# Third product of a chain: eight full passes, or Strassen's seven products over four couples of row tiles

**Trace summary.** The page is one execution under the profiler, slowest core; times in us unless marked ns, Lnnn a source line. Parts: engine busy times, 40 slices in busy tenths (PEclk is TensorE's granted clock), DMA queues, the critical chain, the costliest instruction groups (busy, mean ns, idle before and its releaser), DMA issues.

```text
span 603.8 us, 9210 instructions
## 1 busy us (share of the span) xinstructions
PE 597.7 (99%) x3233; PEld 534.6 (89%) x3233; DVE 392.1 (65%) x720; ACT 212.5 (35%) x396; POOL 80.5 (13%) x111
## 2 busy tenths in 40 slices
PE   8999999999999999999999999999999999999998
PEld 7999999899999999888888788788888888888887
DVE  3589998999989839200003598958383838384744
ACT  4434233346233119211111278533232323333321
POOL 2101010023000000000000005040404040403120
PEclk9999999999999999999999999999999999999999
DMA  9963220362000030200001110131212122221201
GB/s 265 253 188 92 88 71 1 43 199 90 1 1 1 1 36 1 45 1 0 0 0 35 35 36 1 37 104 53 87 52 87 55 84 62 77 77 62 99 7 71
DMA packets 57824, 37.69 MB, mean 62 GB/s; under 512 B 26684, under 2 KB 51516, under 8 KB 57796
## 3 DMA queue, kind: packets, MB, share of 16 engines
q1 hardware_dynamic: 57796, 37.31, 22.2%
HBM read 28.91 MB, written 8.39 MB: 62 GB/s over the span
## 4 chain that ended last, share of the span: by engine, by line
PE 90%; DVE 7%; ACT 2%; DMA 1%; issue 0%; POOL 0%; POOLq 0%
PE acc L1428 48%; PE acc L1568 29%; PE acc L1589 4%; PE aux L1415 2%; DVE q L1052 2%; PE acc L1591 2%; DVE qtmp L1051 1%; PE acc L1597 1%; PE acc L1598 1%; PE aux L1506 1%; DVE w_lo L956 1%; PE acc L1415 1%; DMA g<-in_L_cond_W_dram 1%; DVE a_t L1054 0%; DVE a_t L1058 0%
## 5 line engine op out<-in xcount | busy, mean ns | idle before, releaser
L1428 PE MATMUL acc<-hg_hi,w_hi 128*128 128x352 f32 (+2 forms) x384 | 87.4, 335 | 0.9 <-DVE w_lo L956 0.9
L1428 PE MATMUL acc<-hg_lo,w_hi 128*128 128x352 f32 (+2 forms) x384 | 86.0, 331 | 0.0
L1428 PE MATMUL acc<-hg_hi,w_lo 128*128 128x352 f32 (+2 forms) x384 | 85.8, 331 | 0.0
L1428 PEld LDWEIGHTS acc<-hg_hi,w_hi 128*128 128x128 f32 x384 | 66.3, 188 | 2.4 <-DVE w_lo L956 1.5
L1428 PEld LDWEIGHTS acc<-hg_hi,w_lo 128*128 128x128 f32 x384 | 67.3, 188 | 0.0
L1428 PEld LDWEIGHTS acc<-hg_lo,w_hi 128*128 128x128 f32 x384 | 67.3, 188 | 0.0
L956 DVE TENSOR_TENSOR w_lo<-a_t,w_hi 128x1024 fp32r<-128x1024 f32 (+2 forms) x9 | 9.9, 1105 | 82.1 <-ACT w_hi L611 82.1
L1052 DVE TENSOR_TENSOR q<-q,qtmp 128x1024 f32<-128x1024 f32 x48 | 59.5, 1240 | 1.6
L1201 DVE TENSOR_TENSOR left_lo<-xr,left_hi 128x512 fp32r<-128x512 f32 x64 | 44.0, 696 | 16.6 <-ACT left_hi L776 14.9
L547 POOL TENSOR_TENSOR xr<-xr 128x512 f32<-128x512 f32 x28 | 35.7, 1296 | 130.0 <-DVE left_lo L1201 128.8
L776 ACT CAST left_hi<-xr 128x512 fp32r<-128x512 f32 x64 | 39.5, 621 | 38.3 <-DVE xr L1195 29.2
(11 more groups left out here) (214 smaller groups left out, 1033.5 us busy)
## 6 DMA issues: line engine op xcount, KB each, us to landing
x_st<-in_x_dram SPq DMA_DIRECT2D x64, 128.0 KB, 2.9
out_dram<-part SPq DMA_DIRECT2D x31, 256.0 KB, 2.8
g<-in_L_cond_W_dram SPq DMA_DIRECT2D x8, 512.0 KB, 7.2
w_st<-in_L_cond_W_dram SPq DMA_DIRECT2D x8, 512.0 KB, 5.2
a_t<-in_L_cond_weight_dram SPq DMA_DIRECT2D x8, 512.0 KB, 6.0
w_raw<-in_L_cond_weight_dram SPq DMA_DIRECT2D x8, 512.0 KB, 4.2
a_raw<-in_L_cond_lora_A_dram SPq DMA_DIRECT2D x5, 128.0 KB, 3.4
a_raw<-in_L_cond_lora_A_dram SPq DMA_DIRECT2D x20, 32.0 KB, 2.0
```

Of the source, the lines that this page charges most:

```text
L1428: last = pe.matmul(acc[0:a.shape[-1], slot, bank * BANK:bank * BANK + c1 - c0], a[:, k, :], b[:, k, c0:c1], start=(at == 0 and n == 0), st ...
```

**Timings so far.**

| | before |
|---|---|
| median of three runs | 605.95 us (605.82 to 606.03) |
| the profiled execution's own time | 605.57 us |
| its span in the profile | 603.8 us |
| PE busy | 597.7 us, 99% of the span |
| DVE busy | 392.1 us, 65% |
| ACT busy | 212.5 us, 35% |
| POOL busy | 80.5 us, 13% |
| granted TensorE clock | 0.999 |

**Task.**

```python
x = x + L0(x)   # x W0^T + 0.5 (x A0[lab0]) B0^T      A0, B0 of rank 32, lab0 and lab2 one label a batch
x = x + L1(x)   # x Weff^T, Weff quantised from W1 by a codebook, with a rank-64 delta
x = x + L2(x)   # x W2^T + 0.5 (x A2[lab2]) B2^T
x = x + L3(x)   # x W3^T + 2 * (top-2 gated experts: (x A3^T, 8 experts of rank 16) B3^T)
```

**Patch.** Stage 2 makes C from G's four 512 x 512 blocks. Row tile p of the upper half and tile 4+p of the lower half are a couple, p = 0 to 3, and for each couple seven products of 4 k tiles and 512 columns (M1 to M7) stand where eight block products stood. POOL makes the sums of the left blocks (S1 to S4, D22), DVE those of the right blocks (T1 to T4); ACT and DVE make their high and low parts, ACT copies partial results out of PSUM and DVE adds them. The 296 extra columns are still made in full for each row tile (E1, E2), and the rank-32 part goes in as V1a, V1b and V2, three pieces of 512, 296 and 512 columns. The sums of C's blocks for the first pair (T1, T2 on DVE, T3, T4 on POOL) and the parts of them are made as the blocks come. A's blocks are no longer split as whole row tiles, b3, a0 and the first x are loaded later, and many buffers have another place. The diff, cut to its core:

```diff
+    C_STEPS = (each("M1", "E1a", "M2", "E1b", "E2a", "E2b") + (("V1a", 0), ("V1b", 0)) + by_turns("M6", "M7") + (("V2", 0),)
+               + by_turns("M5", "M3") + each("M4"))
+    C_LEFT = each("A11", "A12", "A21", "A22") + by_turns("S2", "S3") + by_turns("S1", "S4") + each("D22")
+    C_LAST_USE = {"A11": "E1a", "A12": "E1b", "A21": "E2a", "A22": "E2b", "S2": "M6", "S3": "M7", "S1": "M5", "S4": "M3",
+                  "D22": "M4"}
+    C_SUMS = each("S1", "S3", "S2", "S4") + each("D22")
+    C_T_SUMS = each("T1", "T2", "T3", "T4")
+    C_COPIED = (each("M1", "E1", "E2") + (("V1a", 0), ("V1b", 0)) + by_turns("U2", "U3") + (("V2", 0),) + each("C21"))
+    C_ADDED = each("C11") + (("V1a", 0), ("V1b", 0), ("V2", 0)) + by_turns("C22", "C12")
+    C_RIGHT = each("T2") + each("T3") + each("B22") + each("T1") + each("T4")
+    C_TABLES = (("m", 0), ("m", 1), ("m", 2), ("m", 3), ("m", 4), ("g", 0), ("a", 0), ("g", 1), ("a", 1), ("m", 5), ("g", 2),
+                ("a", 2), ("g", 3), ("a", 3), ("m", 6), ("g", 4), ("a", 4), ("g", 5), ("a", 5), ("g", 6), ("a", 6), ("g", 7),
+                ("a", 7), ("m", 7))
...
+        ub = g_lo[:, :, D:D + 4 * R]
...
+        C_X, C_Z = (3, 4, 0, 1), (2, 5, 6, 7)
+        C_E1, C_M2, C_E2 = (5, 2, 7, 6), (6, 5, 2, 7), (7, 6, 5, 2)
+        C_V = {"V1a": 5, "V1b": 6, "V2": 5}
+        C_V_COLS = {"V1a": (0, HD), "V1b": (D, C_ALL), "V2": (HD, D)}
...
+        def c_raw(name, p):
+            m, ks = {"A11": (p, FIRST), "S2": (p, FIRST), "A12": (p, SECOND), "S4": (p, SECOND),
+                     "A21": (HALF + p, FIRST), "S3": (HALF + p, FIRST), "D22": (HALF + p, FIRST),
+                     "A22": (HALF + p, SECOND), "S1": (HALF + p, SECOND)}[name]
+            return a_block(m, ks)
+        def c_left(name, p):
+            slot = C_LEFT.index((name, p)) % 4
+            return ring_hi[:, slot], ring_lo[:, slot]
...
+            for p in range(HALF):
+                pool.wait_ge(c_split, nth(C_LEFT, "A22", p))
+                c_left_sum("S1", "A21", "A22", p, ALU.add)
+                c_left_sum("S3", "A11", "A21", p, ALU.subtract)
+                pool.wait_ge(c_sum, nth(C_SUMS, "S1", p))
+                c_left_sum("S2", "S1", "A11", p, ALU.subtract)
+                pool.wait_ge(c_sum, nth(C_SUMS, "S2", p))
+                c_left_sum("S4", "A12", "S2", p, ALU.subtract)
...
-            def out_c(m, slot):
-                act.copy(cm[:, m, :], acc[:, slot, 0:D]).then_inc(acc_part, 1)
-                act.copy(ce[:, m, :], acc[:, slot, 2 * BANK:2 * BANK + C_W]).then_inc(acc_free, 1)
...
+            def c_left_high(name, p):
+                at = C_LEFT.index((name, p))
+                if at >= 4:
+                    before, q_ = C_LEFT[at - 4]
+                    act.wait_ge(c_step, nth(C_STEPS, C_LAST_USE[before], q_))
+                if name[0] != "A":
+                    act.wait_ge(c_sum, nth(C_SUMS, name, p))
+                act.copy(quartered(c_left(name, p)[0]), c_raw(name, p)).then_inc(c_hd, 1)
...
+            for p in range(HALF):
+                c_copy(c12[:, p], C_X[p], "M1", p, "M1")
+                next_left_high(4 * p + 4)
+                if p == 0:
+                    act.wait_ge(table_split, len(C_TABLES))
+                    act.mul(ub[:, :, 0:R], a_t[:, :, D:C_A], 0.5).then_inc(u_hd, 1)
+                    act.mul(ub[:, FIRST, 2 * R:3 * R], a_t[:, FIRST, D:C_A], -0.5).then_inc(u_hd, 1)
+                    act.wait_ge(u_sum, 1)
+                    act.mul(ub[:, SECOND, 2 * R:3 * R], a_t[:, SECOND, D:C_A], 0.5).then_inc(u_hd, 1)
+                elif p == 1:
+                    c_right_high("T2", 0)
+                elif p == 2:
+                    c_right_high("T2", 1)
+                    c_right_high("T2", 2)
+                else:
+                    c_right_high("T2", 3)
+                    for k in range(HALF):
+                        c_right_high("T3", k)
+                next_left_high(4 * p + 5)
+                c_copy(ce[:, p, :], C_E1[p], "E1", p, "E1b", slice(0, C_W))
+                next_left_high(4 * p + 6)
+                next_left_high(4 * p + 7)
+                c_copy(ce[:, HALF + p, :], C_E2[p], "E2", p, "E2b", slice(0, C_W))
...
+            def copy_x(name, p):
+                if name == "M6":
+                    act.wait_ge(c_added, nth(C_ADDED, "C11", p))
+                c_copy({"M6": c12, "M7": c21}[name][:, p], C_X[p], name, p, name)
+            BETWEEN = ((("B22", 3), ("T1", 0)), (("T1", 1), ("T1", 2)), (("T1", 3), ("T4", 0)), (("T4", 1), ("T4", 2)),
+                       (("T4", 3),), (), (), ())
+            for n, (name, p) in enumerate(by_turns("M6", "M7")):
+                copy_x(name, p)
+                next_left_high(20 + n)
+                for op, k in BETWEEN[n]:
+                    c_right_high(op, k)
+            copy_low_rank("V2")
...
+            def copy_c21(p):
+                act.wait_ge(c_added, nth(C_ADDED, "C22", p))
+                c_copy(c21[:, p], C_X[p], "C21", p, "M4")
...
+            def c_right_sums(k):
+                add_or_take(ct1[:, k], c_block("B12", k), c_block("B11", k), ALU.subtract, c_t_sum)
+                dve.wait_ge(c_t_sum, nth(C_T_SUMS, "T1", k))
+                add_or_take(ct2[:, k], c_block("B22", k), ct1[:, k], ALU.subtract, c_t_sum)
+                add_or_take(c_block("T3", k), c_block("B22", k), c_block("B12", k), ALU.subtract, c_t_sum)
+                dve.wait_ge(c_t_sum, nth(C_T_SUMS, "T2", k))
+                add_or_take(ct4[:, k], c_block("B21", k), ct2[:, k], ALU.subtract, c_t_sum)
...
+            def c_finish(name, p):
+                if name == "M5":
+                    c_add("C22", p, c22, C_Z[p], "M5", "U3")
+                else:
+                    c_add("C12", p, c12, C_Z[p], "M3", "U2")
+            def first_sums(k):
+                dve.wait_ge(c_added, nth(C_ADDED, "C12", k))
+                add_or_take(t1[:, k], c12[:, k], c11[:, k], ALU.subtract, t_sum)
                 dve.wait_ge(t_sum, sum_count("T1", k))
                 add_or_take(t2[:, k], operand("B22", k), t1[:, k], ALU.subtract, t_sum)
...
+            for n, (name, p) in enumerate(by_turns("M5", "M3")):
+                if n < 7:
+                    c_finish(name, p)
+                c_left_low(28 + n)
+                if n == 1:
+                    for half in range(2):
+                        dve.wait_ge(b3_hd, half + 1)
+                        cols = slice(half * HD, (half + 1) * HD)
+                        dve.tensor_tensor(b3_lo[:, cols], b3_f[:, cols], b3_hi[half][:].bitcast(F32),
+                                          ALU.subtract).then_inc(b3_done, 1)
+                if n == 3:
+                    x_turn(0, 0)
+                if n == 7:
+                    c_finish(name, p)
+                if name == "M3":
+                    if p == 2:
+                        dve.wait_ge(b3_t, 1)
+                    first_sums(p)
+                if n == 6:
+                    x_turn(0, 1)
...
-            one_pass(2, 2 * KT + 1, 2 * KT)
...
-            with pe.Fori(0, KT // 2 - 1) as i:
-                for h in range(2):
-                    m = i * 2 + h
-                    pe.wait_ge(w_split, m + 2 * KT + 3)
-                    pe.wait_ge(acc_free, m + 2 * KT + 3)
-                    for k in range(KT):
-                        tile_of(2, k, k, h, three_pairs(2, (h + 1) % 2))
-            pe.wait_ge(u_done, 1)
-            pe.wait_ge(acc_free, U_PASS + 1)
-            small_pass(2, U_PASS)
-            one_pass(2, 3 * KT + 1, 3 * KT - 1)
...
+            def c_product(n, name, p, op, step, start=False):
+                pe.wait_ge(c_split, nth(C_LEFT, name, p))
+                hi, lo = c_left(name, p)
+                for k in range(HALF):
+                    if op in ("B11", "B21"):
+                        if p == 0:
+                            pe.wait_ge(table_split, C_TABLES.index(("m", k if op == "B11" else HALF + k)) + 1)
+                    elif p == 0:
+                        pe.wait_ge(c_right_split, nth(C_RIGHT, op, k))
+                    last = three(c_bank(n), (hi[:, k, :], lo[:, k, :]), (c_right_hi(op, k), c_right_lo(op, k)),
+                                 start=start and k == 0)
+                last.then_inc(c_step, 1)
...
+            for p in range(HALF):
+                if p == 2:
+                    pe.wait_ge(acc_free, 2 + 2 * KT + 1)
+                c_product(C_X[p], "A11", p, "B11", "M1", start=True)
+                if p == 1:
+                    pe.wait_ge(acc_free, 2 + 2 * KT + 1)
+                elif p == 2:
+                    wait_copied("E2", 0)
+                elif p == 3:
+                    wait_copied("E2", 1)
+                c_others(C_E1[p], "A11", p, 0)
+                if p > 0:
+                    wait_copied("E1", p - 1)
+                c_product(C_M2[p], "A12", p, "B21", "M2", start=True)
+                c_others(C_E1[p], "A12", p, 1)
+                if p > 0:
```

(261 more changed lines are left out.)

357 lines of the change are left out of this document (168 added, 189 removed).

**Forecast.** The prediction took PE to bound stage 2, busy for all of a 15.00 us window. From 605.95 us it took 10.9 for saved matmuls and added 1.5 for new stalls: 596.5 us, range 594.5 to 601.0.

**After the run.** The edit hardly moved the run time (-0.28%).

The changed kernel takes 604.51 us (median of 20 runs, 602.94 to 607.63) against 606.06 us before (20 runs): a ratio of 0.9972, 95% interval 0.9963 to 0.9981. It is faster by 1.5 us, where 9.5 us were forecast. The profiled execution took 605.14 us, with a span of 603.4 us.

The account below looks back on a forecast made before the run.

Parts of the forecast that it names:

- The work taken off TensorE: Stage 2: 336 matmuls of 512 columns instead of 384, so 48 fewer at 0.227 us each; PE loses 10.9 us.
- I allow 1.5 us of new stalls: Allowance added to the sum for products waiting on copies or sums in fixed orders, and late last tiles at stage 2's end.
- Nothing is overfull: Stage 2's added work fits: DVE 18.1 of 21.8 us, ACT 15.5 of 21.8 us, four POOL sums in a couple's 12 us.
- the eight products M5 and M3: Tightest stretch of stage 2: 96 matmuls, 21.8 us, with 26 DVE operations, 18.1 us, plus turning two x tiles; nearly full.
- one chain, through a copy, a sum and two splits: Stage 2's end: B21's and T4's last tiles come after the last product; the first pair needs them some 9 us later.
- The way to the other side: Slower case: sixteen products M6, M7, M5, M3 each wait 1.3 us; 21 us of stalls, 616 us; chance of slower 0.07.

**Why the prediction was wrong.**

The prediction was 596.5 us, from 605.95 - 10.9 (matmuls saved) + 1.5 (new stalls), with 601.0 us as the upper end of its range; the kernel took 604.51 us.

- **The work taken off TensorE was right, and a little small.** It counted 48 matmuls of 512 columns fewer, 10.9 us. TensorE began the first pair of row tiles 12.0 us earlier (351.08 against 363.11 us), and inside the new stage it was never idle.
- **The step that failed is the sum of stalls at the end: "I allow 1.5 us of new stalls", from "Nothing is overfull".** In the first pair of row tiles, which follows the new stage, TensorE idled for 8.0 us instead of 0.3 us and ran twice for 3.6 us at its lower clock. The first pair took 45.0 us instead of 33.5 us: where 1.5 us had been allowed, 11.5 of the 12.0 us were given back.
- **The main cause: GpSimd's eight sums at the handoff held VectorE up, and the first pair waits for VectorE.** The prediction costed VectorE at 0.70 us an operation and GpSimd at 1.30 us, as if each had its own time. While GpSimd made the four T4 sums and the first batch's four left sums, VectorE's subtractions of two SBUF operands waited: two that take 1.28 us took 5.19 us. VectorE lost 8.3 us beside these eight sums, and 1.1 us more beside the last T3 sum. With the eight sums left out, and T2 read in T4's place, the kernel took 595.55 us, 9.0 us less and within 1 us of the forecast, and the same twelve subtractions fell from 1008 to 683 ns each. With only the four left sums out it took 602.29 us, so most of the loss lies with the T4 sums. With all the sums kept but made by VectorE, it took 600.91 us: some 4.8 us more work (an estimate, from 0.6 us an operation) on the engine that TensorE waits for, and 3.6 us faster.
- **The sums were moved there by the change.** Before, VectorE made the left sums of the first batch (2.62 us for four) and three of the four T4 sums; GpSimd's share was the last tile's sums.
- **The tight place was looked for too early.** The prediction took the eight products M5 and M3 near the stage's end for the tightest stretch. They held: TensorE's idle time begins only behind the first pair's first product. Of the handoff it followed one chain, through a copy, a sum and two splits, and did not add up what VectorE had to do there. An old pass took 14.4 us for each row tile of C (the last ran from 348.69 to 363.11 us), and VectorE made the parts of one while the next ones ran. Strassen's products complete three of C's four blocks only in the last third of the stage, and VectorE was then busy from 340 to 382 us with no break above 0.51 us.
- **The clock was not in the sum.** Behind the waits TensorE fell twice to its lower level. With three of the waits filled by transposes it kept its clock and the kernel took 603.55 us, 1.0 us less; by the two traces the first fall was hidden behind VectorE and the second cost 1.4 us. Executions of the changed kernel with a mean clock of 0.997 took 602.9 to 603.3 us, those with 0.994 took 604.3 to 605.2 us, and two with 0.992 and 0.988 took 607.05 and 607.63 us.
- **What remains is VectorE's own list.** TensorE's wait of 2.1 us for the low part of the gated experts (`hgt_l`) stood in every variant that moved or left out sums (2.1 to 2.2 us), also without GpSimd's eight. Between the gate chains of the pair's two row tiles VectorE now makes four parts of T1 (2.49 us) where it made one (0.69 us) before. That this is the reason is read from the traces, not tried.
- The way to the other side (sixteen products that each wait for a copy and a split, 616 us) did not happen.

**What to carry to other kernels.**

Fewer matmuls are worth their time only as far as the next stage's operands are ready earlier too: when a stage is shortened, follow its last blocks through copy, sum and split to the first product that uses them, and sum the engine that does it until that point, not until the stage's end. Before work is moved from VectorE to GpSimd because GpSimd is idle, look in the trace at what VectorE's rows cost while GpSimd adds; here eight sums on the idle engine cost 9.0 us (604.51 - 595.55), and on the full one 5.4 us (600.91 - 595.55).

**What was not expected of the hardware.**

A GpSimd sum of two SBUF operands holds up more than one VectorE operation's time: one VectorE subtraction (`t_lo`, the low part of a tile) that takes 0.7 us took 3.51 us, while GpSimd ran a train of three sums (3.75 us, from 362.98 us). VectorE did not get in between them.

```profile
363.78 3.51 DVE L1342 TENSOR_TENSOR t_lo<-t,t_hi 128x512 fp32r<-128x512 f32 x1
```

Beside the last T3 sum and two T4 sums in a row (343.46 to 348.66 us) it did get in: two subtractions took 3.49 us together, from 344.02 us, one delay each, and the four T4 sums took 1.66 to 1.74 us each instead of the 1.30 us of a mean sum, so both engines lost. What makes the difference no run here shows.

The Trainium skill's page "SBUF — State Buffer", section "SBUF: two separate sides", states that the two engines share a pair of ports as an exclusive lock for a whole instruction, and that a VectorE operation with two SBUF inputs contends with a GpSimd operation that reads SBUF. The trace agrees, and it shows the wait of one VectorE operation reaching over several GpSimd instructions. VectorE's `c<-acc,c`, one of whose inputs is PSUM, took its usual 0.69 us beside a GpSimd sum, also as that rule has it:

```profile
332.07 0.69 DVE L1275 TENSOR_TENSOR c<-acc,c 128x512 f32<-128x512 f32 x1 [0.21 <-PE acc L1746]
```

```profile
331.77 1.29 POOL L655 TENSOR_TENSOR c<-c 128x512 f32<-128x512 f32 x1
```

The price of a fall of TensorE's clock depends on what comes after it: two stretches of the same length, 3.6 us at the lower level, cost nothing where the next product had to wait for VectorE anyway, and 1.4 us where it hadn't (one trace of each kernel).
